# Tail of a recommender tower: the order of the last matmuls, and a second layer with the rows as stationary operand

### What is the reference?

```python
# 512 rows, 33 fields, embeddings of 128; 528 pairs of fields
e = stack([tbl_f[ids[:, f]] for f in range(33)], axis=1)
inner = e[:, row] * e[:, col]                    # (512, 528, 128)
fm = relu(einsum('bpd,ad->bpa', inner, attn_W) + attn_b)
scores = einsum('ba,bpa->bp', gnn, fm)
attn = softmax(scores, axis=1)
z = concat([gnn, einsum('bp,bpd->bd', attn, inner) * 100.0], axis=1)
h = concat([z, gnn], axis=1)                     # (512, 384)
h = relu(h @ W_top1 + b_top1)                    # 512
h = relu(h @ W_top2 + b_top2)                    # 256
y = h @ W_top3                                   # (512, 1)
```

### What does the change do?

- y of the last 48 rows (now in banks 3 to 5) is multiplied ahead of the early rows' output row and ahead of the gnn half of the last rows' first layer.
- The last 128 rows' first layer goes to four banks of its own; two of its relus run on VectorE, two on ScalarE.
- Their second layer has h1 as the stationary operand and w2 streaming, so that a row stands on a partition; b2 enters by a matmul of a row of ones with b2. One VectorE operation does relu, the product with w3 and the sum, and a matmul with the identity turns the 128 sums into a row.
- w3, repeated on all partitions, and b2 as a row are loaded from SyncE's queue ahead of the last tile's y loads.
- The last softmax reads its scores from PSUM, without the copy to SBUF.
- The output leaves in two DMAs, of 384 and 128 values.

```diff
+TAIL_BANK = 3
+LAST_BANKS = (6, 7, 0, 1)
+OUT_BANK = 2
...
+        w3_row = scores[:, 0:HID2]
+        b2_row = scores[0:1, HID2:2 * HID2]
+        weighted = expd[:, 0:HID2]
...
+            sp.wait_ge(s_exp, TILES)
+            sp.dma_start(w3_row, AP(tensor=w3.tensor, offset=0, ap=[[0, 128], [1, HID2]])).then_inc(s_rowload, 16)
+            sp.dma_start(b2_row, b2.rearrange("(o n) -> o n", o=1)).then_inc(s_rowload, 16)
...
-            sp.wait_ge(s_mlpact, 14)
-            sp.dma_start(out.rearrange("b o -> o b"), y_sb).then_inc(s_out, 16)
-            sp.wait_ge(s_out, 16)
+            sp.wait_ge(s_mlpact, 7)
+            sp.dma_start(out[0:EARLY, :].rearrange("b o -> o b"), y_sb[:, 0:EARLY]).then_inc(s_out, 16)
+            sp.wait_ge(s_mlpact, 10)
+            sp.dma_start(out[EARLY:BATCH, :].rearrange("b o -> o b"), y_sb[:, EARLY:BATCH]).then_inc(s_out, 16)
+            sp.wait_ge(s_out, 32)
...
+                    dve.wait_ge(s_scores, ALL // 2)
+                    nc.vector.tensor_reduce(neg_max[:, :], pp[:, SCX:SCX + 2, 0:PAIRS // 2], axis=mybir.AxisListType.XY,
+                                            op=ALU.max, negate=True).then_inc(s_max, 1)
...
-                    lower(TILES - 1, row), pp[:, AUX - 1 + j, :].rearrange("p (b h i) -> p b h i", h=2, i=SIDE),
+                    lower(TILES - 1, row), pp[:, TAIL_BANK + j, :].rearrange("p (b h i) -> p b h i", h=2, i=SIDE),
...
+            for m in (1, 3):
+                dve.wait_ge(s_mlp, 8 + m)
+                nc.vector.tensor_scalar(h1[:, m * BATCH + EARLY:(m + 1) * BATCH], pp[:, LAST_BANKS[m], 0:TILE],
+                                        b1_sb[:, m:m + 1], 0.0, ALU.add, ALU.max).then_inc(s_mlpvec, 1)
+            dve.wait_ge(s_rowload, 32)
+            dve.wait_ge(s_mlp, 12)
+            nc.vector.scalar_tensor_tensor(out=weighted, in0=pp[:, OUT_BANK, 0:HID2], scalar=0.0, in1=w3_row,
+                                           op0=ALU.max, op1=ALU.mult, accum_out=y_last[:, :]).then_inc(s_last, 1)
...
+                    nc.scalar.activation(expd[:, :].rearrange("p (c n) -> p c n", c=2), pp[:, SCX:SCX + 2, 0:PAIRS // 2],
+                                         ACT.Exp, bias=neg_max[:, 0:1], accum_out=total[:, 0:1]).then_inc(s_exp, 1)
...
-            scores_out(TILES)
...
+            for m in (0, 2):
+                act.wait_ge(s_mlp, 8 + m)
+                hidden1(EARLY, TILE, m, LAST_BANKS[m])
+            act.wait_ge(s_mlp, 13)
+            nc.scalar.activation(y_sb[:, EARLY:BATCH], pp[0:1, TAIL_BANK, 0:TILE], ACT.Copy).then_inc(s_mlpact, 1)
...
-            def layer2(c0, n, bank, relus):
-                for c in range(4):
-
-                    pe.wait_ge(s_mlpact, relus + max(c + 1, 2))
-                    for m in range(2):
-                        last = nc.tensor.matmul(bank(m), w2_sb[:, c, m * 128:(m + 1) * 128],
-                                                h1[:, c * BATCH + c0:c * BATCH + c0 + n], start=(c == 0), stop=(c == 3))
-                        if c == 3:
...
-            layer2(0, EARLY, lambda m: pp[:, m, 0:EARLY], 0)
-            layer3(0, EARLY, pp[0:1, 2, 0:EARLY], 4)
-
-            pe.wait_ge(s_mlpact, 6)
-            for m in (0, 1, 3):
-                layer1(EARLY, TILE, m, (0,))
-            pe.wait_ge(s_mlpact, 7)
-            layer1(EARLY, TILE, 2, (0,))
+                layer1(0, EARLY, m, m, (0, 1))
+            for c in range(4):
+
+                pe.wait_ge(s_mlpact, max(c + 1, 2))
+                for m in range(2):
+                    last = nc.tensor.matmul(pp[:, m, 0:EARLY], w2_sb[:, c, m * 128:(m + 1) * 128],
+                                            h1[:, c * BATCH:c * BATCH + EARLY], start=(c == 0), stop=(c == 3))
+                    if c == 3:
+                        last.then_inc(s_mlp, 1)
 
             pe.wait_ge(s_tail_rows, 16)
             pe.wait_ge(s_tail_mat, 16 * STACK)
-            pe.wait_ge(s_sc_out, TILES + 1)
+            pe.wait_ge(s_ymul, YEVENTS * (TILES - 1) + CUT_EVENTS)
             for j in range(TPARTS):
                 for c in range(YSTACKS):
-                    last = nc.tensor.matmul(pp[:, AUX - 1 + j, c * STACKED:(c + 1) * STACKED],
+                    last = nc.tensor.matmul(pp[:, TAIL_BANK + j, c * STACKED:(c + 1) * STACKED],
                                             tail_rows[:, YSTACKS * j + c, :], tail_mat[:, YSTACKS * j + c, :],
                                             start=True, stop=True)
                 last.then_inc(s_tail_y, 1)
+
+            for c in range(2):
+                pe.wait_ge(s_mlpact, 4 + c + 1)
+                last = nc.tensor.matmul(pp[0:1, OUT_BANK, 0:EARLY], w3_sb[:, c:c + 1], h2[:, c * BATCH:c * BATCH + EARLY],
+                                        start=(c == 0), stop=(c == 1))
+            last.then_inc(s_mlp, 1)
+
+            pe.wait_ge(s_exp, TILES + 1)
+            for m in range(4):
+                layer1(EARLY, TILE, m, LAST_BANKS[m], (0,))
+            pe.wait_ge(s_ones, 1)
+            pe.wait_ge(s_rowload, 32)
+            pe.wait_ge(s_mlpact, 7)
+            nc.tensor.matmul(pp[:, OUT_BANK, 0:HID2], ones[:, :], b2_row, start=True, stop=False)
+
             pe.wait_ge(s_z, YEVENTS * (TILES - 1) + CUT_EVENTS)
             pe.wait_ge(s_tail_z, TPARTS)
             for m in range(4):
-                layer1(EARLY, TILE, m, (1,))
-            layer2(EARLY, TILE, lambda m: pp[:, AUX - 1 + m, 0:TILE], 7)
-            layer3(EARLY, TILE, pp[0:1, SCX, 0:TILE], 11)
+                layer1(EARLY, TILE, m, LAST_BANKS[m], (1,))
+            for c in range(4):
+                if c % 2 == 0:
+                    pe.wait_ge(s_mlpact, 8 + c // 2)
+                else:
+                    pe.wait_ge(s_mlpvec, c // 2 + 1)
+                last = nc.tensor.matmul(pp[:, OUT_BANK, 0:HID2], h1[:, c * BATCH + EARLY:(c + 1) * BATCH], w2_sb[:, c, :],
+                                        start=False, stop=(c == 3))
+            last.then_inc(s_mlp, 1)
+            pe.wait_ge(s_last, 1)
+            nc.tensor.matmul(pp[0:1, TAIL_BANK, 0:TILE], y_last[:, :], ident[:, :], start=True, stop=True).then_inc(s_mlp, 1)
```

More of the change, by code:

```diff
@@ L134, in field_attention_tower @@
         b2_sb = sb("b2_sb", [128, 2])
+        ones = sb("ones", [1, TILE])
+        y_last = sb("y_last", [TILE, 1])
         tail_rows = emb[1][0:STACKED, 0:TSTACKS * DIM].rearrange("p (m d) -> p m d", d=DIM)
@@ L194, in field_attention_tower @@
         s_mlpact = sem("s_mlpact")
+        s_rowload = sem("s_rowload")
+        s_ones = sem("s_ones")
+        s_mlpvec = sem("s_mlpvec")
+        s_last = sem("s_last")
         s_out = sem("s_out")
@@ L366, in _ @@
             nc.vector.memset(ring0[0][:, :, :], 0.0).then_inc(s_zero, 1)
+            nc.vector.memset(ones[:, :], 1.0).then_inc(s_ones, 1)
             dve.wait_ge(s_split_w, 2)
@@ L447, in softmax_max @@
             def softmax_max(u):
-                dve.wait_ge(s_sc_out, u + 1)
-                nc.vector.tensor_reduce(neg_max[:, :], scores[:, :], axis=AX, op=ALU.max,
-                                        negate=True).then_inc(s_max, 1)
+                if u < TILES:
+                    dve.wait_ge(s_sc_out, u + 1)
+                    nc.vector.tensor_reduce(neg_max[:, :], scores[:, :], axis=AX, op=ALU.max,
+                                            negate=True).then_inc(s_max, 1)
+                else:
+                    dve.wait_ge(s_scores, ALL // 2)
+                    nc.vector.tensor_reduce(neg_max[:, :], pp[:, SCX:SCX + 2, 0:PAIRS // 2], axis=mybir.AxisListType.XY,
+                                            op=ALU.max, negate=True).then_inc(s_max, 1)
                 if u > 0:
@@ L649, in exponentials @@
                 wait(act, s_square, t)
-                nc.scalar.activation(expd[:, :], scores[:, :], ACT.Exp, bias=neg_max[:, 0:1],
-                                     accum_out=total[:, 0:1]).then_inc(s_exp, 1)
+                if t < TILES:
+                    nc.scalar.activation(expd[:, :], scores[:, :], ACT.Exp, bias=neg_max[:, 0:1],
+                                         accum_out=total[:, 0:1]).then_inc(s_exp, 1)
+                else:
+                    nc.scalar.activation(expd[:, :].rearrange("p (c n) -> p c n", c=2), pp[:, SCX:SCX + 2, 0:PAIRS // 2],
+                                         ACT.Exp, bias=neg_max[:, 0:1], accum_out=total[:, 0:1]).then_inc(s_exp, 1)
             high_part(0)
@@ L685, in _ @@
                 relu_y(n)
-            scores_out(TILES)
             act.wait_ge(s_mlpload, 80)
             exponentials(TILES)
[L691 to L697, removed]
-                for m in range(2):
-                    act.wait_ge(s_mlp, done + m + 1)
-                    nc.scalar.activation(h2[:, m * BATCH + c0:m * BATCH + c0 + n], bank(m), ACT.Relu,
-                                         bias=b2_sb[:, m:m + 1]).then_inc(s_mlpact, 1)
@@ L703, in _, with hidden1 @@
-            hidden1(0, EARLY, 0, lambda m: pp[:, m, 0:EARLY])
```

(36 more changed lines are left out.)

### What does the profiler show before the change?

The page is one execution under the profiler, slowest core; times in us unless marked ns, Lnnn a source line. Parts: engine busy times, 40 slices in busy tenths (PEclk is TensorE's granted clock), DMA queues, the critical chain, the costliest instruction groups (busy, mean ns, idle before and its releaser), DMA issues.

```text
span 633.2 us, 11747 instructions
## 1 busy us (share of the span) xinstructions
PE 607.7 (96%) x4697; PEld 438.5 (69%) x4697; DVE 558.4 (88%) x359; ACT 507.1 (80%) x626; POOL 231.3 (37%) x143
## 2 busy tenths in 40 slices
PE   2599999999999999999999999999999999999997
PEld 1267787877776777676766777777666777776765
DVE  3298989899999999999999999999999999999922
ACT  2278899999898888978899888978898878788732
POOL 6785688857888568887000000000000000000000
PEclk9989999999999999999999999999999999999998
DMA  2112211122113422221302000110002511002210
GB/s 63 50 30 105 76 32 30 35 105 71 34 31 108 144 74 52 51 66 34 134 2 77 22 22 23 22 41 3 2 1 77 153 42 42 22 2 80 60 46 2
DMA packets 44086, 32.68 MB, mean 52 GB/s; under 512 B 22849, under 2 KB 40385, under 8 KB 43522
## 3 DMA queue, kind: packets, MB, share of 16 engines
q1 hardware_dynamic: 39234, 14.90, 9.5%
q0 software_dynamic: 4800, 17.05, 8.6%
HBM read 20.85 MB, written 11.08 MB: 50 GB/s over the span
## 4 chain that ended last, share of the span: by engine, by line
PE 90%; issue 3%; DVE 3%; POOL 2%; ACT 1%; DMA 1%; DVEq 0%; ACTq 0%
PE pp L773 37%; PE pp L758 25%; PE pp L804 19%; PE pp L814 4%; POOL rows L330 2%; PE pp L724 2%; PE pp L857 1%; PE pp L847 1%; DVE low L413 1%; DVE prod L387 1%; DMA rows<-in_tbl_dram,ids_sb 0%; PE pp L732 0%; PE pp L865 0%; ACT fm L620 0%; DMA ids_sb<-in_ids_dram 0%
## 5 line engine op out<-in xcount | busy, mean ns | idle before, releaser
L620 ACT ACTIVATE fm<-pp,attn_b_sb 128x944 f32<-128x944 f32 (+8 forms) x384 | 311.3, 854 | 84.3 <-PE pp L758 44.4
L387 DVE TENSOR_TENSOR prod<-emb 128x2112 f32<-128x2112 f32 (+2 forms) x128 | 301.7, 2358 | 29.9 <-ACT emb L558 19.1
L413 DVE TENSOR_TENSOR low<-prod,high 128x1416 fp32r<-128x1416 f32 (+2 forms) x128 | 207.8, 1623 | 18.7 <-ACT high L612 17.7
L346 POOL DMA_INDIRECT rows<-in_tbl_dram,ids_sb x99 | 183.5, 1854 | 50.4 <-issue 28.3
L758 PE MATMUL pp<-prod,wT 128*128 128x348 f32 (+2 forms) x512 | 183.2, 480 | 3.7 <-DVE prod L387 2.5
L612 ACT ACTIVATE high<-prod 128x1416 fp32r<-128x1416 f32 (+2 forms) x128 | 178.4, 1394 | 2.6 <-DVE prod L387 2.6
L773 PE MATMUL pp<-high,w_hi 128*128 128x472 f32 (+2 forms) x384 | 168.5, 439 | 0.0
L773 PE MATMUL pp<-high,w_lo 128*128 128x472 f32 (+2 forms) x384 | 144.1, 375 | 0.0
L773 PE MATMUL pp<-low,w_hi 128*128 128x472 f32 (+2 forms) x384 | 143.8, 374 | 0.0
L758 PEld LDWEIGHTS pp<-prod,wT 128*128 128x128 f32 x512 | 92.3, 191 | 60.6 <-issue 29.7
L804 PE MATMUL pp<-fm,diag 128*32 128x264 f32 (+2 forms) x2560 | 127.8, 345 | 0.1
(11 more groups left out here) (68 smaller groups left out, 164.4 us busy)
## 6 DMA issues: line engine op xcount, KB each, us to landing
rows_scratch<-rows POOLq DMA_DIRECT2D x4, 2048.0 KB, 7.7
yrows<-rows_scratch SPq DMA_DIRECT2D x29, 256.0 KB
rows<-in_tbl_dram,ids_sb POOLq DMA_INDIRECT x132, 3.6
square_scratch<-square SPq DMA_DIRECT2D x4, 528.0 KB, 2.7
ymat<-square_scratch SPq DMA_DIRECT2D x116, 16.0 KB
rows<-in_W_top_dram SPq DMA_DIRECT2D x1, 768.0 KB, 4.8
emb<-rows_scratch SPq DMA_DIRECT2D x1, 768.0 KB, 8.1
square_scratch<-ytmp SPq DMA_DIRECT2D x1, 512.0 KB, 3.2
```

The costliest lines, as they stand in the source:

```text
L346: pool.indirect_dma_start(out=rows[:, f, :], out_offset=None, in_=tables[f], in_offset=bass.IndirectOffsetOnAxis(ap=ids_sb[:, t, f:f + 1], ...
L387: return nc.vector.tensor_tensor(o, a, b, ALU.mult)
L413: nc.vector.tensor_tensor(low[:, s, 0:YBANKS * sh.ycols].rearrange("p (c g i) -> p c g i", c=YBANKS, g=sh.rows), split_pairs(n), high[:, s ...
L620: return nc.scalar.activation(dst, src, ACT.Relu, bias=attn_b_sb[:, 0:1])
```

### How fast was the old version?

| what | value |
|---|---|
| median of 3 runs | 634.45 us |
| profiled execution: time, span | 634.96 us, 633.2 us |
| PE busy (weight loads beside it) | 607.7 us, 96% (438.5) |
| DVE busy | 558.4 us, 88% |
| ACT busy | 507.1 us, 80% |
| chain that ended last | PE 90%, issue 3%, DVE 3% |
| the chain's share at L857, L847 over the whole span | 1% each |

### What happened to the run time?

Change in run time: -0.52%.

The changed kernel takes 630.65 us (median, 630.21 to 631.58) against 634.37 us (633.18 to 634.70) of the kernel before on the same occasions: a ratio of 0.9948, 95% interval 0.9935 to 0.9961. That is 3.7 us less by the medians, and within the range 630.1 to 632.2; the forecast was 630.9. The profiled execution took 631.39 us with a span of 629.6 us, where before it was 634.96 us and 633.2 us.

A forecast was written before the change was run, and what follows sets the result against it. The prediction took TensorE to bound the kernel to the end of its tail. Gains of 1.7, 1.8 and about 0.2 us, with the end's cost unchanged at about 0.9, were summed to 3.6 us, giving 630.9 us, range 630.1 to 632.2.

The forecast's parts named there:

- its three gains: In the tail: earlier last first layer 1.7 us, shorter last second layer 1.8, relus on two engines 0.2; sum given as 3.6.
- y starts at the end of the early second layer, and the last first layer some 1.7 us earlier: Tail: y starts at 618.14 instead of 620.51, its reduction is ready at 623.4; the first layer's second half starts 1.7 us earlier.
- The second layer falls from 3.56 to 1.8 us because the clock stays full: Last 128 rows: same columns, half the weight loads, hardly an idle gap ahead; 1.8 us instead of 3.56 at full clock.
- the rival of a clock that falls all the same: Last second layer stays at 3.5 us, time 632.6 us; called more likely than the load stall, no chance of its own.
- The relus on two engines save about 0.2: Between the last 128 rows' first and second layers: relus split over two engines save about 0.2 us.
- the b2 row: TensorE's matmul for b2 ahead of the last first layer's second half: estimated 0.45 us, from the 1.45 of 384 columns.
- The end costs as much as before, about 0.9: Behind the last second layer: VectorE operation, turning matmul and waits cost about 0.9 us, as much as before the last copy.
- The tail's loads must land before 618.2, and the softmax without its copy helps them to: Tail's loads, issued from 614.30 to 616.1 before, must land before 618.2; softmax without score copy issues them about 0.6 us earlier.
- The two new loads might stall the last tile's y: SyncE's queue: two new loads hold back the last tile's y loads; a 5 us stall gives 635.9; slower had chance 0.02.

### Why was the prediction right?

The main cause is the order of TensorE's instructions. Here y stands for the matmuls of the last 48 rows whose result VectorE reduces, "early" for the layers of the first 384 rows, and "last" for those of the last 128. With y moved ahead of the early output row and of the gnn half of the last first layer, and nothing else changed, the kernel took 631.13 us against 634.04, a ratio of 0.9947; the whole change had 0.9948. The medians differ by 2.9 and 3.7 us, but at an equal mean clock (0.995) the executions of the changed kernel, 631.39 and 631.58 us, are longer than those with the order alone (630.96 to 631.31). With the order put back and the rest of the change kept, it took 634.93 us against 634.04 (ratio 1.0011). Two things follow from the order: the last first layer starts sooner, and TensorE has no gap, so its clock stays full.

From the first piece of the chain behind the early second layer to the start of the last copy, in us, from the profiled executions (each figure is a difference of two starts, or of a start and an end; all instructions of the second layer are counted):

| kernel | to the last first layer | to the last second layer | second layer | to the last copy | sum |
|---|---|---|---|---|---|
| before | 7.58 | 1.17 | 3.56 | 0.88 | 13.19 |
| changed | 5.70 | 1.00 | 1.95 | 1.01 | 9.66 |
| before, order alone changed | 5.28 | 1.18 | 2.05 | 0.91 | 9.42 |
| changed, order put back | 8.39 | 1.58 | 2.96 | 1.00 | 13.93 |
| before, gap filled with unused matmuls | 7.58 | 1.17 | 2.05 | 0.91 | 11.71 |

The change takes 3.53 us out of this sum: 1.88 by the earlier start, 1.61 in the second layer, 0.17 ahead of it, less 0.13 behind it. The two profiled executions, which lost about as much of the clock in their start (0.50 and 0.83 from 30 to 35 and 35 to 40 us before, 0.62 and 0.70 after), took 634.96 and 631.39 us, 3.57 less. The forecast was 3.6 us less; its three gains, 1.7, 1.8 and 0.2, add up to 3.7.

- **y starts at the end of the early second layer, and the last first layer some 1.7 us earlier.** Right: 1.88 us earlier (7.58 to 5.70), and bound by TensorE instead of VectorE, as said: the reduction was done 0.81 us ahead.
- **The second layer falls from 3.56 to 1.8 us because the clock stays full.** Right in the mechanism, and 0.15 short in the size: it took 1.95 us (624.84 to 626.79) at a granted clock of 1.00. The halved weight loads did little: with all its 16 the old form took 2.05 us at full clock, and what lies behind it was 0.10 shorter (0.91 and 1.01), so that both forms need 2.96 us from the second layer's start to the last copy. With the unused matmuls in the gap the clock alone brought a ratio of 0.9983 (0.9973 to 0.9992), about 1.1 us of the total by the interval's middle and 1.5 by the chain (13.19 - 11.71).
- **The clock.** In the kernel before, matmuls rested for 2.36 us, and the clock read 0.50, that is 1.2 GHz of 2.4, for some 3 us behind that; with the rest filled it read 1.00, and in the changed kernel too, so that the rival of a clock that falls all the same (632.6 us) did not come about. The Trainium skill, "TensorE: Matmul & The Clock Gate", Part 1, says that the gate goes by how busy TensorE has been recently and knows half and full rate only; the traces agree, with 0.50 and 1.00, and mixtures only where a stretch holds the change.
- **The relus on two engines save about 0.2.** Close: 0.17 (1.17 to 1.00). But the b2 row that the new form needs, estimated at 0.45, stood on the chain with 0.62 us, more than the relus and the tail's loads (below) gave back, and the changed kernel's sum is 0.24 us above that of the order alone (9.66 against 9.42).
- **The end costs as much as before, about 0.9.** 1.01 against 0.88.
- **The tail's loads must land before 618.2, and the softmax without its copy helps them to.** Right, and worth about 0.2 us. The loads were issued 0.64 us sooner (613.66 against 614.30), and the last of them landed near 617.4, ahead of y's first weight load at 617.66. With the copy kept and the order alone changed, the last one landed near 617.8, y's first weight load began at 617.89, behind 0.60 us without one, and y's piece of the chain took 2.92 us instead of 2.68. That this wait was for the loads is read from the times; no run tested it alone.
- **The two new loads might stall the last tile's y.** They did not: they pushed those loads back by 0.78 us (576.10 against 575.32), and no wait of TensorE is recorded from 570 to 612 us.

### What carries over to other kernels?

In a tail where TensorE waits for another engine, first look for independent matmuls that can go behind the one that the other engine needs: here two groups of matmuls moved behind y were worth all of the gain that could be measured. Read the granted clock of the stretch behind the gap before a matmul's form is blamed for its duration, and try the order and the new form each alone: the new form added matmul time, a VectorE operation and two loads, and returned nothing that could be measured.

### What was not expected of the hardware?

- A rest of 2.36 us in an otherwise full stream of matmuls was followed by a clock of 0.50 in all three profiled executions of the kernel before; with rests of 0.64 and 0.21 us in its place the clock read 1.00. Where it went down differed: 1.4 us after matmuls resumed in one execution, and at once in two; the sum to the last copy was nearly the same (13.19 us in the first, 12.99 in one of the others), the loss only moved from the second layer to the first.
- At full clock 16 instructions of 128 columns with a 128 x 128 weight load each took 2.05 us, 8 of 256 columns with half the loads 1.95: of eight weight loads of 0.19 us each no more than 0.10 us showed, the rest ran beside other matmuls.
- Executions of one kernel lie in groups about 1 us apart, also where the tail's clock read 1.00. Part of it lies in the first 40 us: two profiled executions with the same tail differed by 0.72 us, and the granted clock from 35 to 40 us was 0.73 in the longer and 0.98 in the shorter. Why the start differs was not settled.
